# A Gram matrix made of two float32r products instead of one float32 product, with new lists of loads and order

## The chip, the cores and the metric

The program runs on all 8 cores of one Trainium2 chip; each core computes 8 of the 64 graphs, and no core waits for another. The metric is the device time of the slowest core in microseconds (us). Of an execution that was recorded by the profiler there are also the span of each core (first to last instruction) and the granted clock of TensorE.

The engines are called as the profile calls them: PE (TensorE, matmul), PEld (its weight loads), DVE (VectorE), ACT (ScalarE), POOL (GpSimd) and SP (SyncE, which only issues the loads and stores).

## The reference, cut to what matters

Four layers of graph networks on 64 graphs of 128 nodes with 256 features. Each layer is `x = x + layer(relu(layernorm(x)))`:

```python
x = x + L0(h, adj, mask)   # soft-maxed scalar weights: w = q . (adj @ k), L = softmax(w) * v
x = x + L1(h, adj)         # adj * exp(q k^T), normalised by rows, times v
x = x + L2(h, adj)         # adj * exp(leaky(tanh(s_i + s_j))), normalised by rows, times h w
x = x + L3(h, adj)         # hypergraph convolution, twice

def hypergraph_conv(x, adj, W, b):
    H  = (adj != 0)                       # 128 x 128, zeros and ones
    w  = adj[:, 0, :]                     # the first row of adj
    Dn = 1 / (H @ w)                      # 0 where H @ w <= 0
    Be = 1 / H.sum(over nodes)            # 0 where the sum is 0
    return Dn * (H @ (Be * (H^T @ (x @ W^T)))) + b

y = hypergraph_conv(layer_norm(relu(hypergraph_conv(x, adj, W1, b1))), adj, W2, b2)
```

`H diag(Be) H^T` is the same 128 x 128 matrix in both convolutions: the Gram matrix G. It is computed once for each graph, with one more column that gives `H @ w`. It depends on adj alone, so it can be computed at any time ahead of layer 3.

## The kernel before, in words

**Tiling.** A core's 8 graphs are 4 pairs, numbered 0 to 3. A pair's features are one tile of 128 nodes x (2 graphs x 256). Tiles carry the pair's number (`H_0`, `adm_2`), or the number of a buffer where there are only two (`has_0`, `has_1` for pairs 0 and 2, 1 and 3). psum has four tiles of two banks; a pair uses its own.

**Order.** Each engine has one instruction stream. `program(engine)` walks through a list of names written out by hand in `ORDER`: `gram.2` is the step `gram` for pair 2. Within an engine the steps run strictly in this order; between engines they wait on semaphores. A name with a digit belongs to that layer (`turn0`, `rstd2`). SP's loads have no list in the kernel before; they stand one after the other in the code.

**Layer 0, the head of the program.** PE first computes `m0`, a product of the two halves of the weights wqk0 (512 KB, tile `raw_0`). Then for each pair: `turn0` transposes the normalised features (four transposes against `ident`), `gather0` multiplies them with the adjacency, which POOL has multiplied with the mask and 1/std before (step `masked`, tile `adm`). `vecs` and `m1` are products of the weights wqk1 (513 KB, `raw_1`) for layer 1: `vecs` multiplies bias columns with them, nine products of one column in two rows of the order, `m1` has 257 columns. `project0_a` and `project0_b` need high and low parts of m0 and of the weights wv0 (256 KB): ACT makes the high part of wv0 (`hi_wv0`, L415), POOL the low part (`lo_wv0`, L303).

**Two kinds of products.** `product` (L855) multiplies whatever pairs of operands it is given, into one psum region, one after the other. With float32 operands the trace shows each matmul as two. Where it matters the kernel uses float32r operands: a number is split in a high part (rounded to float32r) and a low part (the rest), and three products are summed: low x high, high x low, high x high.

**The Gram matrix.** DVE makes `has` (adj != 0, with its column sums `cnt` in the same instruction) and `binv` (maximum with 1 at L767, then reciprocal at L769). POOL's step `scaled` makes `bhas` = has x binv (L375, a pair at a time) and copies the first row of adj into its last column (L377). PE's `gram` multiplies has with bhas, one float32 product of 128 x 129 for each graph. ACT takes it out of psum (`gram_out`), DVE makes Dn of it (`deg`), later `scaleG`.

**Other steps of POOL** that the prediction names: `rstd` (L309, the power -0.5 of the variance, for each layer and pair), `full1` (L313, hT = hT_hi + hT_lo, 128 x 512), `xv` (L399, features plus a row of biases, 128 x 512; its tile is called `xb`), `lo_w2` (L303). `rstd2.0` is read by `s2.0` on DVE (L808), whose result is transposed on PE in `turn_s.0`.

**Loads** are issued by SP in this order before: wqk0 (512 KB), the two halves of x of pair 0 (128 KB each), cols (12 KB), adjT of pair 0 (128 KB), wqk1 (513 KB), wv0 (256 KB), x of pair 1 (256 KB), adjT of pair 1 (128 KB), then the rest.

Of the kernel before, what the change touches and what calls it, by code (L numbers as in the profile page):

```python
# [21 lines left out]
ORDER = {  # L22
    "tensor": """
        m0 turn0.0 gather0.0 vecs m1 project0_a.0 turn0.1 gather0.1 project0_b.0 project0_a.1 turn_w.0
        project0_b.1 turn0.2 turn_soft.0 gather0.2 turn0.3 gather0.3 turn_w.1 project0_a.2 project0_b.2
# [2 lines left out]
        scores1.1 values1b.1 bw2 mix1.2 turn2.0 values1a.2 average1.1 scores1.2 values1b.2 turn1.3 hidden2.0
        gram.3 turn_s.0 average1.2 turn2.1 mix1.3 values1a.3 average2.0 scores1.3 values1b.3 turn2.2 turn_D.0
        hidden2.1 average1.3 turn_s.1 hidden2.2 gather.0 average2.1 turn_s.2 turn2.3 first_0.0 first_1.0  # L30
        turn_D.1 hidden2.3 average2.2 turn_s.3 second_b.0 turn_D.2 gather.1 second_a.0 average2.3 first_1.1
        gather.2 turn_sq.0 turn_D.3 first_0.1 first_0.2 gather.3 first_1.2 second_b.1 second_a.1 first_0.3
# [4 lines left out]
        stats0.0 aggr0.0 eps0.0 neg0.0 has.0 lo_m0 lo0.0 stats0.1 aggr0.1 eps0.1 has.1 neg0.1 stats0.2 binv.0
        aggr0.2 eps0.2 binv.1 stats0.3 lo0.1 aggr0.3 eps0.3 neg0.2 w0_b.0 w0_a.0 lo_m1 neg0.3 wrow.0 w0_a.1
# [24 lines left out]
    "gpsimd": """
        bqk rstd0.0 masked.0 lo_wv0 rstd0.1 masked.1 rstd0.2 rstd0.3 scaled.0 scaled.1 masked.2 masked.3 xv.0
        lo_wv1 rstd1.0 beta rstd1.1 full1.0 gamma rstd1.2 scaled.2 full1.1 xv.1 full1.2 rstd1.3 rstd2.0 lo_w2
        scaled.3 lo_w31 rstd2.1 xv.2 full1.3 xv.3 lo_w32 rstd2.2 rstd3.0 rstd2.3 xb.0 xb.1 rstd3.1 xbh.0 xb.2
        rstd3.2 sqsum.0 rstd3.3 xbh.1 xbh.2 rstd_h_b.0 rstd_h_a.0 xb.3 sqsum.1 sqsum.2 rstd_h_b.1 rstd_h_a.1
# [1045 lines left out]
```

## Time and profile before

| | us |
|---|---|
| runs shown | 107.39, 110.54, 106.25; median 107.39 |
| the profiled execution, its own time | 105.61 |
| its span, slowest core (the eight: 102.4 to 103.5) | 103.5 |
| PE busy | 97.0 (94%) |
| DVE busy | 83.1 (80%) |
| ACT busy | 72.5 (70%) |
| POOL busy | 69.7 (67%) |

An engine's busy time is the sum over its instructions; what is missing from the span are waits and issue. PE overlaps matmuls that follow each other, so the pitch of its matmuls (from start to start) is shorter than what the profile gives as the duration of one. In a timeline a row that stands for several instructions (x4) gives the start of the first, and the time from there to the end of the last. A bracket at the end of such a row is idle time of the engine just before it, with what ended it.

### The profile page before, as it was taken

What the parts mean: (1) busy time and instruction counts of PE and PEld (TensorE: products, weight loads), DVE (VectorE), ACT (ScalarE), POOL (GpSimd) and SP (SyncE); (2) the same over time, 40 slices, a digit from 0 to 9 for tenths busy, and PEclk for the clock granted to TensorE, in tenths of its full rate; (3) what the DMA queues carried; (4) which work ended last, traced back from release to release, by engine and by line L of the source; (5) the groups of instructions that cost most, each with busy time, mean ns of one, the idle gap of its engine ahead of it and who ended that gap; (6) DMA issues with size and microseconds to landing.
All of it is one profiled execution on the core that took longest, in us unless ns stands there. A gap on an engine that the chain in (4) does not pass through costs nothing.

```text
span 103.5 us, 2262 instructions; the slowest of 8 cores (102.4 to 103.5 us)
## 1 busy us (share of the span) xinstructions
PE 97.0 (94%) x656; PEld 87.8 (85%) x656; DVE 83.1 (80%) x385; ACT 72.5 (70%) x181; POOL 69.7 (67%) x91
## 2 busy tenths in 40 slices
PE   6996799999999999999999999999999999999960
PEld 6974778767788999999999997998999999999920
DVE  0153398999889998999999999999989728878990
ACT  4034537488546858999985899999999999990000
POOL 4043273938997979599799611948694998779720
PEclk9999999999999999999999999999999999999998
DMA  2888999830000000000000000000000000000225
GB/s 35 289 226 238 322 341 186 274 160 24 0 0 3 0 3 0 10 0 0 0 0 6 0 0 0 0 0 3 6 0 3 0 0 0 6 0 13 89 101 203
DMA packets 3583, 6.57 MB, mean 64 GB/s; under 512 B 498, under 2 KB 1778, under 8 KB 3572
## 3 DMA queue, kind: packets, MB, share of 16 engines
q1 hardware_dynamic: 3572, 6.44, 20.5%
q8 instruction: 5, 0.08, 0.3%
q14 instruction: 6, 0.05, 0.2%
HBM read 5.39 MB, written 1.05 MB: 62 GB/s over the span
## 4 chain that ended last, share of the span: by engine, by line
PE 76%; DVE 9%; DMA 8%; issue 2%; SPq 2%; DVEq 0%
PE psum L855 68%; DMA raw<-in_wqk_dram 8%; PE psum L851 7%; DVE XA L662 1%; DVE H L657 1%; DVE XA L796 1%; DVE wrow L746 1%; PE psum L989 1%; DVE stats L596 1%; DVE hT L730 0%; DVE var L648 0%; DVE hT L645 0%; DVE m_lo L672 0%; SPq L257 0%; SPq L262 0%
## 5 line engine op out<-in xcount | busy, mean ns | idle before, releaser
L309 POOL TENSOR_TENSOR rstd<-var,minus_half 128x2 f32<-128x2 f32 x16 | 11.5, 723 | 12.4 <-DVE var L609 12.2
L628 DVE TENSOR_TENSOR hT_lo<-psum,hT_hi 128x512 fp32r<-128x512 f32 x16 | 10.8, 676 | 2.4 <-ACT hT_hi L580 2.3
L431 ACT ACTIVATE H<-XA,nmr 128x256 f32<-128x256 f32 x16 | 7.2, 500 | 6.9 <-DVE nmr L615 6.9
L441 ACT ACTIVATE hT_hi<-psum 128x512 fp32r<-128x512 f32 x12 | 7.2, 598 | 4.6 <-PE psum L851 4.6
L855 PE MATMUL psum<-pw_lo,hidden_hi 128*128 128x258 f32 x32 | 9.6, 300 | 0.1
L855 PE MATMUL psum<-hT_lo,pw_hi 128*128 128x256 f32 x32 | 9.5, 298 | 0.0
L855 PE MATMUL psum<-pw_hi,hidden_lo 128*128 128x258 f32 x32 | 9.1, 283 | 0.0
L855 PE MATMUL psum<-pw_hi,hidden_hi 128*128 128x258 f32 x32 | 9.0, 282 | 0.0
L855 PE MATMUL psum<-hT_hi,pw_lo 128*128 128x256 f32 x32 | 9.0, 280 | 0.0
L855 PE MATMUL psum<-hT_hi,pw_hi 128*128 128x256 f32 x32 | 8.9, 279 | 0.0
L855 PE MATMUL psum<-vy,eb 128*128 128x257 f32 x32 | 8.6, 390 | 0.1
L851 PE MATMUL psum<-ident,H 128*128 128x128 f32 x48 | 7.3, 275 | 0.0
L855 PE MATMUL psum<-mv_lo,hT_hi 128*128 128x512 f32 x16 | 7.0, 438 | 0.1
L471 ACT ACTIVATE hidden_hi<-psum,cols 128x256 fp32r<-128x256 f32 x16 | 6.7, 483 | 0.0
L460 ACT ACTIVATE raw<-psum,cols 128x256 f32<-128x256 f32 x16 | 6.7, 486 | 0.1
L636 DVE TENSOR_TENSOR hidden_lo<-raw,hidden_hi 128x512 fp32r<-128x512 f32 x8 | 6.1, 760 | 0.7 <-ACT raw L460 0.5
L851 PEld LDWEIGHTS psum<-ident,H 128*128 128x128 f32 x48 | 5.6, 140 | 1.3 <-issue 0.5
L313 POOL TENSOR_TENSOR hT<-hT_hi,hT_lo 128x512 f32<-128x512 f32 x4 | 5.3, 1332 | 1.9 <-DVE hT_lo L628 1.9
L596 DVE BATCH_NORM_STATS2 stats<-XA 128x6 f32<-128x256 f32 x14 | 5.2, 415 | 1.7 <-DMA XA<-in_x_dram 1.6
L399 POOL TENSOR_TENSOR xb<-XB,rows 128x512 f32<-128x512 f32 x4 | 5.3, 1316 | 1.9 <-DVE XB L753 1.9
L855 PEld LDWEIGHTS psum<-pw_lo,hidden_hi 128*128 128x128 f32 x32 | 6.0, 189 | 0.4 <-issue 0.3
L855 PE MATMUL psum<-mv_hi,hT_hi 128*128 128x512 f32 x16 | 6.3, 395 | 0.0
(169 smaller groups left out, 364.0 us busy)
## 6 DMA issues: line engine op xcount, KB each, us to landing
raw<-in_w_dram SPq DMA_DIRECT2D x2, 512.0 KB, 11.7
out_dram<-XA SPq DMA_DIRECT2D x4, 256.0 KB, 2.1
XA<-in_x_dram SPq DMA_DIRECT2D x3, 256.0 KB, 8.4
raw<-in_wqk_dram SPq DMA_DIRECT2D x1, 513.0 KB, 7.8
raw<-in_wqk_dram SPq DMA_DIRECT2D x1, 512.0 KB, 3.8
adjT<-in_adjT_dram SPq DMA_DIRECT2D x4, 128.0 KB, 7.7
wv<-in_wv_dram SPq DMA_DIRECT2D x2, 256.0 KB, 7.8
adj<-in_adj_dram SPq DMA_DIRECT2D x1, 512.0 KB, 11.0
```

What stands on the lines that cost most here:

```text
L309: gp.tensor_tensor(rstd[g][:, :], var[g][:, :], minus_half[:, :], ALU.pow).then_inc(s_ln[g], 1)
L313: gp.tensor_tensor(hT[g][:, :, :, :], hT_hi[g][:, :, :, :].bitcast(F32), hT_lo[g][:, :, :, :].bitcast(F32), ALU.add).then_inc(s_full, 1)
L399: gp.tensor_tensor(xb[g][:, :, :], XB[g][:, :, :], wide(bv_bc), ALU.add).then_inc(s_xv, 1)
L431: last = sc.activation(H[g][:, b, :], X[l][g][:, b, :], ACT.Relu, bias=nmr[g][:, b:b + 1])
L441: sc.activation(hT_hi[g][:, :, :, :], quarters(g, A), ACT.Copy).then_inc(s_hi[l], 1)
L460: last = sc.activation(hidden[g][:, k, :, :], src[:, i, :, :], ACT.Relu, bias=b1_col[:, k:k + 1])
L471: last = sc.activation(hidden_hi[g % 2][:, k, :, :], src[:, i, :, :], ACT.Relu, bias=b1_col[:, k:k + 1])
L596: last = v.bn_stats(stats[g][:, b, :], src[:, b, :])
L628: v.tensor_tensor(hT_lo[g][:, :, :, :].rearrange("p c b n -> p (c b n)"), flat(g, A), hT_hi[g][:, :, :, :].bitcast(F32).rearrange("p c b n ...
L636: v.tensor_tensor(hidden_lo[g % 2][:, half, :, :], hidden[g][:, half, :, :], hidden_hi[g % 2][:, half, :, :].bitcast(F32), ALU.subtract).t ...
L851: return nc.tensor.transpose(dst, src, ident[:, :])
L855: last = mm(dst, a, b, start=(i == 0), stop=(i == len(terms) - 1))
```

## The change

The Gram step of a pair was, for each of its two graphs, one float32 product `has^T x bhas` of 129 columns. It is now, for each graph, two float32r products: `has` is stored as float32r (zeros and ones), and `bhas` comes in two parts, `bhas_lo` and `bhas_hi`. They are made of a high and a low part of `binv` and, for the column of the degree, of the first row of adj. The width is 130 instead of 129: the last column stands twice. POOL's step `scaled` thus has a cast of binv, two casts of the column, three subtractions and two multiplications of 128 x 2 x 128, instead of one multiplication and one copy. `gram_out` leaves the double column out.

The order lists of all engines are new. SP has a list of its own now, and its loads another order. Other steps have the same instructions as before.

```diff
 ORDER = {
+    "sync": """
+        x_a wqk0 x_b cols x.1 adjT.0 wqk1 adjT.1 wv0 x.2 mask_rows x.3 adjT.2 adjT.3 adj wv1 w2 rows w32 w31
+    """,
     "tensor": """
-        m0 turn0.0 gather0.0 vecs m1 project0_a.0 turn0.1 gather0.1 project0_b.0 project0_a.1 turn_w.0
+        m0 turn0.0 gather0.0 turn0.1 m1 gather0.1 vecs project0_a.0 project0_b.0 project0_b.1 turn_w.0
...
-        has = [sb(f"has_{s}", [P, PAIR, P]) for s in range(2)]
-        bhas = [sb(f"bhas_{s}", [P, PAIR, P + 1]) for s in range(2)]
+        has = [sb(f"has_{s}", [P, PAIR, P], F32R) for s in range(2)]
+        bhas_hi = [sb(f"bhas_hi_{s}", [P, PAIR, P + 2], F32R) for s in range(2)]
+        bhas_lo = [sb(f"bhas_lo_{s}", [P, PAIR, P + 2], F32R) for s in range(2)]
+        binv_hi, binv_lo = each("binv_hi", [P, PAIR], F32R), each("binv_lo", [P, PAIR], F32R)
...
-            sp.dma_start(raw[0][:, :], wqk0_in).then_inc(s_wqk0, 16)
-            sp.dma_start(XA[0][:, 0, :], x[0][:, 0, :]).then_inc(s_x[0], 16)
...
+            for step, g in program("sync"):
+                if step == "x" and g > 0:
+                    sp.dma_start(XA[g][:, :, :], x[g]).then_inc(s_x[g], 16)
+                if step == "x_a":
+                    sp.dma_start(XA[0][:, 0, :], x[0][:, 0, :]).then_inc(s_x[0], 16)
...
                 if step == "scaled":
...
-                    gp.tensor_tensor(bhas[g % 2][:, :, 0:P], has[g % 2][:, :, :],
-                                     binv[g][:, :].unsqueeze(2).broadcast_to([P, PAIR, P]), ALU.mult)
-                    gp.tensor_copy(bhas[g % 2][:, :, P], adjT[g][:, :, 0]).then_inc(s_bhas, 1)
+                    gp.tensor_copy(binv_hi[g][:, :], binv[g][:, :])
+                    for column in (P, P + 1):
+                        last = gp.tensor_copy(bhas_hi[g % 2][:, :, column], adjT[g][:, :, 0])
+                    last.then_inc(s_bhas, 1)
+                    pool.wait_ge(s_bhas, 3 * g + 1)
+                    gp.tensor_tensor(binv_lo[g][:, :], binv[g][:, :], binv_hi[g][:, :].bitcast(F32), ALU.subtract)
+                    for column in (P, P + 1):
+                        last = gp.tensor_tensor(bhas_lo[g % 2][:, :, column], adjT[g][:, :, 0],
+                                                bhas_hi[g % 2][:, :, P].bitcast(F32), ALU.subtract)
+                    last.then_inc(s_bhas, 1)
+                    gp.tensor_tensor(bhas_hi[g % 2][:, :, 0:P], has[g % 2][:, :, :].bitcast(F32),
+                                     binv_hi[g][:, :].bitcast(F32).unsqueeze(2).broadcast_to([P, PAIR, P]), ALU.mult)
+                    pool.wait_ge(s_bhas, 3 * g + 2)
+                    gp.tensor_tensor(bhas_lo[g % 2][:, :, 0:P], has[g % 2][:, :, :].bitcast(F32),
+                                     binv_lo[g][:, :].bitcast(F32).unsqueeze(2).broadcast_to([P, PAIR, P]), ALU.mult
+                                     ).then_inc(s_bhas, 1)
...
                 if step == "gram_out":
                     act.wait_ge(s_G_mm, g + 1)
-                    sc.activation(G[g][:, :, :], flat(g, B, PAIR * (P + 1)).rearrange("p (b n) -> p b n", b=PAIR),
+                    sc.activation(G[g][:, :, :], flat(g, B, PAIR * (P + 2)).rearrange("p (b n) -> p b n", b=PAIR)[:, :, 0:P + 1],
                                   ACT.Copy).then_inc(s_G, 1)
...
                 if step == "gram":
-                    pe.wait_ge(s_bhas, g + 1)
+                    pe.wait_ge(s_bhas, 3 * g + 3)
                     pe.wait_ge(s_X[1], g + 1)
                     for b in range(PAIR):
-                        last = product(flat(g, B)[:, b * (P + 1):(b + 1) * (P + 1)],
-                                       [(has[g % 2][:, b, :], bhas[g % 2][:, b, :])])
+                        last = product(flat(g, B)[:, b * (P + 2):(b + 1) * (P + 2)],
+                                       [(has[g % 2][:, b, :], part[g % 2][:, b, :]) for part in (bhas_lo, bhas_hi)])
                     last.then_inc(s_G_mm, 1)
```

PE, the head of the program before: `raw_0` are the weights wqk0, `raw_1` wqk1, `mv0_lo` and `hT_hi_0` the operands of project0_a of pair 0.

```order
L855 MATMUL psum_3<-raw_0 128x256 x4
L851 MATMUL psum_0<-ident,H_0 128x128 x4
L855 MATMUL psum_0<-H_0,adm_0 128x256 x2
L855 MATMUL psum_2<-cols,raw_1 128x1 x4
L855 MATMUL psum_2<-bqk,ones 128x1
L855 MATMUL psum_3<-raw_1 128x257 x2
L855 MATMUL psum_2<-raw_1 128x257 x2
L855 MATMUL psum_0<-mv0_lo,hT_hi_0 128x512
```

The same place after the change:

```order
L877 MATMUL psum_3<-raw_0 128x256 x4
L873 MATMUL psum_0<-ident,H_0 128x128 x4
L877 MATMUL psum_0<-H_0,adm_0 128x256 x2
L873 MATMUL psum_1<-ident,H_1 128x128 x4
L877 MATMUL psum_3<-raw_1 128x257 x2
L877 MATMUL psum_2<-raw_1 128x257 x2
L877 MATMUL psum_1<-H_1,adm_1 128x256 x2
L877 MATMUL psum_2<-cols,raw_1 128x1 x4
L877 MATMUL psum_2<-bqk,ones 128x1
L877 MATMUL psum_0<-mv0_lo,hT_hi_0 128x512
```

turn0.1 (`ident,H_1`) now stands ahead of the products of wqk1, m1 ahead of vecs, and gather0.1 (`H_1,adm_1`) between them, ahead of the first project0_a.

SP's loads before, from the first:

```order
L259 DMA raw_0<-in_wqk0_dram 128x1024
L260 DMA XA_0<-in_x_dram 128x256
L261 DMA XA_0<-in_x_dram 128x256
L262 DMA cols<-in_cols_dram 128x24
L257 DMA adjT_0<-in_adjT_dram 128x256
L264 DMA raw_1<-in_wqk1_dram 128x1026
L265 DMA wv0<-in_wv0_dram 128x512
L254 DMA XA_1<-in_x_dram 128x512
L257 DMA adjT_1<-in_adjT_dram 128x256
```

And after the change:

```order
L261 DMA XA_0<-in_x_dram 128x256
L269 DMA raw_0<-in_wqk0_dram 128x1024
L263 DMA XA_0<-in_x_dram 128x256
L267 DMA cols<-in_cols_dram 128x24
L259 DMA XA_1<-in_x_dram 128x512
L265 DMA adjT_0<-in_adjT_dram 128x256
L271 DMA raw_1<-in_wqk1_dram 128x1026
L265 DMA adjT_1<-in_adjT_dram 128x256
L273 DMA wv0<-in_wv0_dram 128x512
```

The first half of x of pair 0 stands ahead of wqk0, all of x of pair 1 ahead of adjT of pair 0 and of wqk1, and wv0 behind adjT of pair 1.

POOL in the middle of the program before, from rstd of layer 1, pair 2 (`hT_1` is full1.1, `xb_1` xv.1, `rstd_0` here rstd2.0):

```order
L309 TENSOR_TENSOR rstd_2<-var_2,minus_half 128x2
L375 TENSOR_TENSOR bhas_0<-has_0,binv_2 128x2x128
L377 COPY bhas_0<-adjT_2 128x2
L313 TENSOR_TENSOR hT_1<-hT_hi_1,hT_lo_1 128x512
L399 TENSOR_TENSOR xb_1<-XB_1,rows 128x512
L313 TENSOR_TENSOR hT_2<-hT_hi_2,hT_lo_2 128x512
L309 TENSOR_TENSOR rstd_3<-var_3,minus_half 128x2
L309 TENSOR_TENSOR rstd_0<-var_0,minus_half 128x2
L303 TENSOR_TENSOR pw2_lo<-w2,pw2_hi 128x516
L375 TENSOR_TENSOR bhas_1<-has_1,binv_3 128x2x128
L377 COPY bhas_1<-adjT_3 128x2
```

After the change, from scaled.3 on, which directly follows scaled.2 there (rstd1.2, full1.1 and the eight instructions of scaled.2 stand ahead of these rows, in that order):

```order
L384 CAST binv_hi_3<-binv_3 128x2
L386 CAST bhas_hi_1<-adjT_3 128x2 x2
L389 TENSOR_TENSOR binv_lo_3<-binv_3,binv_hi_3 128x2
L391 TENSOR_TENSOR bhas_lo_1<-adjT_3,bhas_hi_1 128x2 x2
L394 TENSOR_TENSOR bhas_hi_1<-has_1,binv_hi_3 128x2x128
L397 TENSOR_TENSOR bhas_lo_1<-has_1,binv_lo_3 128x2x128
L322 TENSOR_TENSOR hT_2<-hT_hi_2,hT_lo_2 128x512
L318 TENSOR_TENSOR rstd_3<-var_3,minus_half 128x2
L421 TENSOR_TENSOR xb_1<-XB_1,rows 128x512
L312 TENSOR_TENSOR pw2_lo<-w2,pw2_hi 128x516
L421 TENSOR_TENSOR xb_2<-XB_2,rows 128x512
L318 TENSOR_TENSOR rstd_0<-var_0,minus_half 128x2
```

Both scaled steps now come ahead of full1.2 (`hT_2`), and xv.1, lo_w2 and xv.2 (`xb_2`) ahead of rstd2.0 (`rstd_0`).

## Rows read from the trace of the kernel before

**Rows 1.** Head of the page: span, and busy time of each engine.

```profile
span 103.5 us, 2262 instructions; the slowest of 8 cores (102.4 to 103.5 us)
...
PE 97.0 (94%) x656; PEld 87.8 (85%) x656; DVE 83.1 (80%) x385; ACT 72.5 (70%) x181; POOL 69.7 (67%) x91
```

**Rows 2.** Stretches of the span: window, its length, then the columns of the first line.

```profile
core 3: us, PE busy (x) PEld busy (x) DVE busy (x) ACT busy (x) POOL busy (x), PEclk, DMA share, GB/s
7.80:10.40 2.60, 1.71 (x9) 1.03 (x7) 0.84 (x2) 1.08 (x2) 0.81 (x2) 1.00 0.88 243
10.40:13.00 2.60, 2.11 (x15) 2.00 (x16) 1.01 (x3) 1.36 (x3) 0.76 (x1) 1.00 0.98 323
40.00:50.00 10.00, 10.00 (x81) 9.74 (x80) 9.63 (x46) 9.60 (x27) 8.64 (x9) 1.00 0.01 2
60.00:70.00 10.00, 9.88 (x75) 9.07 (x74) 9.60 (x47) 9.81 (x28) 4.24 (x4) 1.00 0.00 0
```

**Rows 3.** The chain of waits: start, length, engine or load (us).

```profile
3.06 7.79 DMA raw<-in_wqk_dram
```

**Rows 4.** Timeline of PE, the first 26 us: start, length, instruction, idle time before.

```profile
5.00 2.98 PE L855 MATMUL psum<-raw 128*128 128x256 f32 x8
...
8.87 1.10 PE L855 MATMUL psum<-H,adm 128*128 128x256 f32 x4 [0.46 <-POOL adm L368]
...
10.89 1.05 PE L855 MATMUL psum<-cols,raw 128*128 128x1 f32 x8 [0.92 <-DMA raw<-in_wqk_dram]
11.81 0.36 PE L855 MATMUL psum<-bqk,ones 128*128 128x1 f32 x2
12.03 1.98 PE L855 MATMUL psum<-raw 128*128 128x257 f32 x8
...
15.35 0.63 PE L851 MATMUL psum<-ident,H 128*128 128x128 f32 x4
...
22.01 1.10 PE L855 MATMUL psum<-H,adm 128*128 128x256 f32 x4
```

**Rows 5.** Timeline of ACT: the high part of wv0.

```profile
11.53 0.63 ACT L415 ACTIVATE mv_hi<-wv 128x512 fp32r<-128x512 f32 x1 [2.00 <-DMA wv<-in_wv_dram]
```

**Rows 6.** Timeline of PE: a Gram step and longer products; last, the page's group.

```profile
29.71 0.61 PE L855 MATMUL psum<-bhas,has 128*128 128x129 f32 x4
...
43.52 0.28 PE L855 MATMUL psum<-hT_hi,m_lo 128*128 128x256 f32 x1
43.64 0.28 PE L855 MATMUL psum<-hT_hi,m_hi 128*128 128x256 f32 x1
...
51.01 1.03 PE L855 MATMUL psum<-vy,eb 128*128 128x257 f32 x4
...
L855 PE MATMUL psum<-vy,eb 128*128 128x257 f32 x32 | 8.6, 390 | 0.1
```

**Rows 7.** Timeline of the weight loads: two of float32r in a row.

```profile
30.05 0.19 PEld L855 LDWEIGHTS psum<-mv_lo,hT_hi 128*128 128x128 f32 x1
30.16 0.19 PEld L855 LDWEIGHTS psum<-mv_hi,hT_lo 128*128 128x128 f32 x1
```

**Rows 8.** Timeline of POOL: a scaled step, a masked step, rstd1.2, full1.2.

```profile
18.55 0.61 POOL L375 TENSOR_TENSOR bhas<-has,binv 128x256 f32<-128x256 f32 x1
19.11 0.19 POOL L377 COPY bhas<-adjT 128x2 f32<-128x2 f32 x1
...
20.22 0.61 POOL L368 TENSOR_TENSOR adm<-adjT,mr 128x256 f32<-128x256 f32 x1
...
37.85 0.70 POOL L309 TENSOR_TENSOR rstd<-var,minus_half 128x2 f32<-128x2 f32 x1 [0.47 <-DVE var L609]
...
42.98 1.28 POOL L313 TENSOR_TENSOR hT<-hT_hi,hT_lo 128x512 f32<-128x512 f32 x1 [1.26 <-DVE hT_lo L628]
```

**Rows 9.** DVE: the count's maximum (min/median/max ns); then the timeline, s2.0.

```profile
L767 DVE TENSOR_SCALAR cnt<-cnt x4: 150/160/691, 14.8 to 45.2; 128x2 f32<-128x2 f32 x4
...
50.53 0.16 DVE L808 TENSOR_TENSOR s<-psum,rstd 128x2 f32<-128x2 f32 x1
```

More of the change, by code:

```diff
@@ L28 @@
[L28 to L32, printed above, removed]
@@ L33 @@
-        turn_sq.1 first_1.3 second_a.2 turn_sq.2 scatter_a.0 scatter_b.0 second_b.2 second_a.3 turn_sq.3
-        scatter_a.1 second_b.3 scatter_b.1 scatter_b.2 scatter_a.2 scatter_a.3 scatter_b.3
+        m0 turn0.0 gather0.0 turn0.1 m1 gather0.1 vecs project0_a.0 project0_b.0 project0_b.1 turn_w.0
+        project0_a.1 turn0.2 turn_soft.0 gather0.2 gather0.3 turn0.3 turn_w.1 project0_a.2 project0_b.2
+        turn_soft.1 project0_a.3 turn_w.2 turn1.0 gram.0 gram.1 project0_b.3 mix1.0 turn_soft.2 turn_w.3
@@ new lines @@
+        values1a.0 turn1.1 scores1.0 values1b.0 mix1.1 turn_soft.3 values1a.1 average1.0 scores1.1 turn1.2
+        values1b.1 gram.2 bw2 values1a.2 mix1.2 turn2.0 average1.1 scores1.2 values1b.2 turn1.3 gram.3
+        hidden2.0 average1.2 turn_s.0 mix1.3 turn2.1 values1a.3 average2.0 scores1.3 values1b.3 turn2.2
+        turn_D.0 hidden2.1 average1.3 turn_s.1 hidden2.2 gather.0 turn_s.2 average2.1 first_0.0 turn2.3
+        first_1.0 turn_D.1 average2.2 hidden2.3 turn_D.2 turn_s.3 gather.1 second_b.0 average2.3 first_1.1
@@ L35 @@
+        first_0.1 gather.2 turn_D.3 turn_sq.0 second_a.0 first_1.2 first_0.2 gather.3 second_b.1 second_a.1
+        turn_sq.1 first_1.3 first_0.3 second_b.2 second_a.2 turn_sq.2 scatter_a.0 scatter_a.1 scatter_b.0
+        second_a.3 turn_sq.3 second_b.3 scatter_b.1 scatter_a.2 scatter_b.2 scatter_a.3 scatter_b.3
     """,
     "vector": """
[L37 to L38 removed]
@@ L62 @@
+        square_1.3 hi_h_0.3 square_0.3 scaleH.3
     """,
     "gpsimd": """
[L64 to L67, printed above, removed]
@@ L68 @@
-        sqsum.3 rstd_h_a.2 rstd_h_b.2 xbh.3 rstd_h_a.3 rstd_h_b.3
+        rstd0.0 masked.0 rstd0.1 bqk masked.1 lo_wv0 scaled.0 rstd0.2 masked.2 rstd0.3 masked.3 scaled.1
+        lo_wv1 xv.0 rstd1.0 beta rstd1.1 full1.0 gamma rstd1.2 full1.1 scaled.2 scaled.3 full1.2 rstd1.3 xv.1
+        lo_w2 xv.2 rstd2.0 full1.3 rstd2.1 lo_w31 xv.3 rstd3.0 rstd2.2 xb.0 rstd2.3 lo_w32 xbh.0 rstd3.1 xb.1
+        rstd3.2 sqsum.0 xbh.1 xb.2 rstd3.3 xbh.2 rstd_h_b.0 sqsum.1 rstd_h_a.0 xb.3 sqsum.2 rstd_h_a.1
+        rstd_h_b.1 sqsum.3 rstd_h_b.2 rstd_h_a.2 xbh.3 rstd_h_a.3 rstd_h_b.3
```

93 lines of the change are left out of this document (47 added, 46 removed).

## The prediction

> **What bounds the kernel now.** I read the page's head first: the span is 103.5 us and PE is busy for 97.0 of it [rows 1], so the other engines matter only where PE waits for them. The stretches say where that is [rows 2]: from 40 to 50 us PE has no gap at all, while in the head (7.8 to 10.4 us) it works 1.71 of 2.60 us. The timeline of PE names the gaps of the head [rows 4]: 0.46 us before the first gather0, whose masked adjacency comes from POOL, and 0.92 us before `vecs`, for the weights wqk1, which land at 3.06 + 7.79 = 10.85 us [rows 3]. Later PE hardly stops: it is busy for 9.88 of 10 us from 60 to 70 us [rows 2]. So three things can move the end: what PE does per product, when wqk1 lands, and whether an engine that PE has to wait for gets late.
>
> **The Gram products.** Before, a Gram step is two float32 products, and each shows as two passes of PE: four rows, 0.61 us from the first start to the last end, one short matmul being 0.28 long, so a start every (0.61 - 0.28) / 3 = 0.11 us [rows 6]. Four steps are 16 passes. After, a step is two float32r products for each of two batches: again four matmuls a step, 16 in all. The change lowers PE's time only if a float32r matmul of 130 columns takes less than 0.11 us. No row shows float32r below 256 columns, so I bound it:
> - Below: with 256 columns a float32r matmul starts 0.12 us after the last (43.52, 43.64 [rows 6]). If the columns alone counted, 130 would take 0.12 x 130/256 = 0.06 us, and the change would save 16 x 0.05 = 0.8 us.
> - Above: full float32 takes (1.03 - 0.39) / 3 = 0.21 us a pass of 257 columns, one being 390 ns, and two passes (`vy,eb`, [rows 6]). If a short float32r product lost its speed and paid as much per column, it would take 2 x 0.21 x 130/257 = 0.22 us: 16 x 0.11 = 1.7 us more.
> - Between them stands the weight load, which each matmul has ahead of it. Products of a single column still start (11.81 - 10.89) / 8 = 0.115 us apart [rows 4]: 128 columns of weights set that. That this holds for float32r too is seen where two of its loads follow each other with no long matmul between: 30.05 and 30.16, 0.11 us [rows 7].
>
> I take 0.11 us, since it is the only row with float32r weights, and so **0.0 us** for the Gram products. The lower end needs a faster weight load than any row has.
>
> **The head.** SP's list is new. Ahead of wqk1's end lay 1421 KB; now x of pair 1 (256 KB) stands ahead of it as well. The load ran at 243 to 323 GB/s then [rows 2], so wqk1 lands 0.8 to 1.1 us later, at about 11.8. In exchange PE does turn0.1 before it waits: four transposes, 0.63 us to the last end [rows 4], which at 0.28 for one are some 0.45 us of work. On the core of the profile, where PE waited for wqk1, this gives 0.95 - 0.45 = +0.5 us; where wqk1 was there in time, part of it is slack. I take **+0.4 us**; the ends are -0.4 (nothing lands later, and turn0.1 fills the gap) and +1.1 (turn0.1 brings nothing). Three other edits of the head cost nothing:
> - wqk0 goes from the first place to the second, 0.45 us later. m0 started at 5.00, and the H of pair 0, on which PE's next step waits, needs the second half of x, whose place is unchanged.
> - adjT of pair 0 stands behind the same 256 KB, so the first gather0 starts up to 1 us later, at 9.9. With turn0.1 it is done at 9.9 + 0.9 + 0.45 = 11.25, before wqk1 is there.
> - wv0 has 384 KB more ahead, some 1.4 us: ACT's copy (11.53, 0.63 us [rows 5]) starts at 12.9, POOL's low part (128x512, 1.28 us as in [rows 8]) ends at about 14.9. PE needs it at 11.8 + 1.7 (m1) + 0.9 (gather0.1) + 1.1 (vecs) = 15.5, each from its own row less the overlap of the last matmul [rows 4].
>
> **POOL.** A `scaled` step was 0.61 + 0.19 us, with a little overlap 0.7 [rows 8]. Now it is six small instructions and two products: 6 x 0.19 + 2 x 0.61 = 2.4 us end to end, less their overlap, plus a wait for its own result; I take 2.2, so 4 x 1.5 = 6 us more in all.
> - Pairs 0 and 1: ahead of masked.2 stood two of them (1.4 us), now one (2.2). It ended at 20.22 + 0.61 [rows 8] and is read at 22.01 [rows 4]: 0.8 us later fits.
> - Pairs 2 and 3: here POOL is 8.64 of 10 us busy [rows 2], and both now come before full1.2. From 37.85 the list asks for rstd 0.70, full 1.28, scaled 2.2 and 2.2, full 1.28, rstd 0.70, xv 1.28, the low part of w2 1.28, xv 1.28, rstd2.0 0.70 (all the large ones here are 128x512): 12.9 us, to 50.75. The 1.26 us in which POOL waited at 42.98 is used up. What reads rstd2.0 is s2.0 on DVE, which ran at 50.53 [rows 9], and PE's turn_s.0 stands right behind that. So a slack of some 5 us has become none: 0 to 0.6 us late, I take **+0.1**.
>
> On DVE the row of the count's maximum shows 0.16 us in the middle and 0.69 at worst [rows 9], once, under a POOL instruction. The Trainium skill, "SBUF — State Buffer", section "Who interferes with whom", explains such rows and speaks against this change: DVE and GpSimd share a port pair, and whichever comes second waits for the other's whole instruction. By that rule the 6 us more on POOL would cost DVE perhaps 0.5 us for each further such meeting; off PE's path it changes nothing, and the sum keeps +0.1.
>
> **Sum.** 0.0 + 0.4 + 0.1 = +0.5 us on 105.61 us, the profiled execution's own time (span 103.5 and 2.1 around it), so 106.1. The runs shown are 106.25, 107.39 (the median) and 110.54; the two that lie near the profile average 106.8, and I put the sum on them: **107.3 us**.
>
> **Rivals.**
> - *Short float32r products fall to float32's rate.* Place: the 16 Gram matmuls, each followed on PE by work that has been waiting. Price +1.7, so 106.8 + 0.5 + 1.7 = **109.0**, 2.1% slower. It decides once a start-to-start is above about 0.21 us. For it: all float32r products of this kernel have 256 columns or more, so nothing excludes it. Against it: the weight load alone explains why 256 columns cost 0.12.
> - *POOL becomes the one that PE waits for*, at rstd2.0 and what follows it in the same list. Price: each meeting with DVE as the worst one of [rows 9] costs 0.69 - 0.16 = 0.53 us; three of them ahead of turn_s.0, with no slack left, are 1.6 us, so 106.8 + 0.5 + 1.6 = **108.9**. It decides once POOL is 2 us late. Against it: from 60 to 70 us POOL is idle for 5.8 of 10 us [rows 2], where it would catch up, so the loss could only be paid once.
> - *The columns alone count* (0.06 us): 106.8 + 0.5 - 0.8 = **106.5**, within 2%. Against it: the two loads 0.11 us apart. The Trainium skill, "TensorE: Matmul & The Clock Gate", section "Back-to-back issue gap", has about 81 ns a matmul for a stream of load and matmul at 128 columns; by that figure the saving would be an estimated 16 x 0.03 = 0.5 us and the time 106.8.
> - *The new lists close the gaps*: 0.46 + 0.92 [rows 4] and half as much again in waits that busy PE rows hide are 2.1 us: 106.8 - 2.1 = **104.7**. Against it: wqk1 lands later, not earlier.
> - That the change doesn't do what it says is the forecast itself as far as PE goes: as many matmuls as there were passes.
>
> **Chances.** Forecast 0.50, float32's rate 0.24, closed gaps 0.12, POOL 0.08, columns alone 0.06. About 2% (2.1 us) is what a measurement of this kernel can tell from no change. The first rival lies just beyond it (0.14 of its 0.24), POOL half (0.04), the forecast's tail 0.01: slower 0.19. Half of the closed gaps and a little more: faster 0.07. Within 2%: 0.74. The range takes in the forecast with the runs' spread (106.3 to 108.4), the first rival with some of its own, and the upper half of the closed gaps: 105.4 to 109.7; outside lies about 0.2.
>
> **What would show it.** The Gram group of PE: 16 rows, starts 0.11 us apart (0.06 or 0.22 name a rival). wqk1's landing at 11.8 and project0_a.0 at about 15.5. POOL at 45 to 51 us without idle time, rstd2.0 at about 50, and turn_s.0 waiting little. The forecast is wrong if PE shows waits of more than 0.5 us between 20 and 90 us, or if it has fewer than before.

## The result: 4.8% slower

| | median us | ratio to the kernel before (95%) |
|---|---|---|
| the kernel before | 107.27 | |
| the changed kernel | 110.78 (110.62 to 111.62) | 1.048 (1.040 to 1.057) |

The forecast was 107.3, with a range up to 109.7; the time lies above it. Some executions lose several per cent on one die: the ratios leave them out, as does e7's time below, and without them the kernel before averages 105.8 us and the changed one 111.0. So the change costs 5.1 us, where the forecast had put 0.5 on a base of 106.8. The profiled execution took 111.28 us, with a span of 109.1; before, 105.61 and 103.5 [rows 1]. The head of the page after:

```profile
span 109.1 us, 2286 instructions; the slowest of 8 cores (107.3 to 109.1 us)
...
PE 99.3 (91%) x656; PEld 89.1 (82%) x656; DVE 85.9 (79%) x385; ACT 71.9 (66%) x181; POOL 74.5 (68%) x115
...
PE 58%; DVE 28%; DMA 5%; issue 5%; DVEq 0%; SPq 0%
```

The last line is the share of each engine in the chain that ended last. In the page of the kernel before the same line reads:

```profile
PE 76%; DVE 9%; DMA 8%; issue 2%; SPq 2%; DVEq 0%
```

PE is busy 2.3 us longer and idle 3.3 us longer (5.6 us of span less 2.3), and the chain runs through DVE for 28% of the span instead of 9%. POOL's 4.8 us more of work do not show in the chain at all. Which stretch that is, the same window of both kernels says (columns as in [rows 2]; first before, then after):

```profile
33.00:43.00 10.00, 10.00 (x81) 9.62 (x81) 9.28 (x41) 8.00 (x19) 8.11 (x10) 1.00 0.01 4
```

```profile
33.00:43.00 10.00, 8.37 (x62) 7.55 (x61) 9.76 (x45) 6.45 (x16) 8.01 (x12) 1.00 0.00 1
```

**Where the time goes.** Although the lists differ, there are points at which both kernels have done exactly the same products (the Gram matrix aside). The table compares the end of the last product at such points, in the profiled executions: how much later the slowest core is than the slowest core of the kernel before, and in brackets how much later the mean over the 8 cores is. It is worked out from the traces of all cores; the first line names each point by the start of that product in the kernel before, on the core of its profile.

| point, us | 33.6 | 39.3 | 66.3 | 89.7 | 99.9 (PE's end) |
|---|---|---|---|---|---|
| changed kernel | +1.3 (0.6) | +3.5 (2.7) | +3.6 (2.9) | +5.8 (5.1) | +5.8 (5.1) |
| old Gram, new lists (e1) | +0.5 (0.1) | +2.6 (2.2) | +2.8 (2.4) | +5.0 (4.5) | +5.1 (4.5) |
| 14 warm-ups (e7) | 0.0 (-0.2) | +2.3 (2.0) | +2.5 (2.2) | +4.7 (4.3) | +4.6 (4.3) |
| maximum by columns (e5) | +0.6 (-0.1) | +1.3 (0.7) | +1.5 (0.9) | +3.7 (3.1) | +3.6 (3.0) |
| both causes taken away (e12) | +0.2 (-0.1) | +0.6 (0.2) | +0.7 (0.3) | +1.1 (0.7) | +1.4 (1.0) |

So of the changed kernel's 5.8 us 1.3 come from the head, 2.2 from one place at 34 to 39 us and 2.1 from 66 to 90 us; between these the loss only stays, since PE is the bound there and has no slack to win it back.

**The Gram products.** PE's timeline after, from the fourth row of the first step to the last of the second:

```profile
31.50 0.27 PE L877 MATMUL psum<-bhas_hi,has 128*128 128x130 f32 x1
31.61 0.28 PE L877 MATMUL psum<-bhas_lo,has 128*128 128x130 f32 x1
31.72 0.28 PE L877 MATMUL psum<-bhas_hi,has 128*128 128x130 f32 x1
31.83 0.27 PE L877 MATMUL psum<-bhas_lo,has 128*128 128x130 f32 x1
31.94 0.28 PE L877 MATMUL psum<-bhas_hi,has 128*128 128x130 f32 x1
```

A start every 0.11 us: the float32 pitch of [rows 6]. The 16 of them take some 1.8 us from start to start, as the 16 passes did. The change's main edit is worth nothing on PE.

**The middle.** PE's timeline after; the bracket is its idle time:

```profile
39.62 0.36 PE L877 MATMUL psum<-hT_lo,m_hi 128*128 128x256 f32 x1 [1.44 <-issue]
42.49 1.14 PE L877 MATMUL psum<-vy,eb 128*128 128x257 f32 x4 [0.19 <-DVE eb L811]
...
67.24 1.14 PE L877 MATMUL psum<-vy,eb 128*128 128x257 f32 x4 [0.40 <-DVE eb L837]
73.54 0.36 PE L877 MATMUL psum<-pw_lo,hT_hi 128*128 128x258 f32 x1 [0.39 <-DVE hT_lo L650]
...
95.48 0.36 PE L877 MATMUL psum<-pw_lo,hidden_hi 128*128 128x258 f32 x1 [0.55 <-DVE hidden_lo L658]
```

All are waits for DVE: the first, whose releaser the view does not name, waits for `hT_lo` of pair 1, which ended at 39.52. DVE was late there for four products, each far above its usual duration. DVE's timeline:

```profile
34.43 1.86 DVE L789 TENSOR_SCALAR cnt<-cnt 128x2 f32<-128x2 f32 x1
...
38.85 0.67 DVE L650 TENSOR_TENSOR hT_lo<-psum,hT_hi 128x512 fp32r<-128x512 f32 x1
...
39.61 0.14 DVE L789 TENSOR_SCALAR cnt<-cnt 128x2 f32<-128x2 f32 x1
...
41.08 1.36 DVE L811 TENSOR_TENSOR eb<-ea,adjT 128x256 f32<-128x256 f32 x1
...
47.03 0.39 DVE L811 TENSOR_TENSOR eb<-ea,adjT 128x256 f32<-128x256 f32 x1
...
70.57 1.39 DVE L837 TENSOR_TENSOR eb<-ea,adjT 128x256 f32<-128x256 f32 x1
...
92.94 2.39 DVE L658 TENSOR_TENSOR hidden_lo<-raw,hidden_hi 128x512 fp32r<-128x512 f32 x2
```

And POOL's at the same times:

```profile
34.37 1.91 POOL L361 TENSOR_TENSOR raw<-raw,cols 128x1024 f32<-128x1024 f32 x1
...
40.87 1.28 POOL L322 TENSOR_TENSOR hT<-hT_hi,hT_lo 128x512 f32<-128x512 f32 x1
...
70.38 1.30 POOL L428 TENSOR_TENSOR xb<-xb,XA 128x512 f32<-128x512 f32 x1
...
93.02 1.76 POOL L405 TENSOR_TENSOR squares<-squares 128x512 f32<-128x512 f32 x1 [0.64 <-ACT squares L501]
```

The count's maximum takes 1.86 us at 34.43 and 0.14 us at 39.61. At 34.43 POOL's product of gamma had begun 0.06 us before; it ended at 36.28, DVE's maximum at 36.29. Each of the four starts inside a POOL instruction and ends 0.01 to 0.55 us after it: DVE waited for all that was left of that instruction (for `hidden_lo` it is the second of the two that the row holds). In the mean over the cores these stretched rows of DVE add up to about 5 us, against about 2 us before, where the longest maximum took 0.69 [rows 9].

The order within DVE's list matters as well. In the kernel before, `hT_lo` of pair 1 came ahead of the maximum, which then held up nothing that PE was waiting for:

```profile
35.75 0.65 DVE L628 TENSOR_TENSOR hT_lo<-psum,hT_hi 128x512 fp32r<-128x512 f32 x1
...
36.71 0.69 DVE L767 TENSOR_SCALAR cnt<-cnt 128x2 f32<-128x2 f32 x1
```

In the changed list the maximum stands ahead of it.

**The head.** After, on the profile's core:

```profile
7.17 3.78 PE L877 MATMUL psum<-raw 128*128 128x256 f32 x8 [1.96 <-DMA raw<-in_wqk_dram]
10.74 1.06 PE L873 MATMUL psum<-ident,H 128*128 128x128 f32 x4
11.60 1.72 PE L877 MATMUL psum<-H,adm 128*128 128x256 f32 x4
```

m0 starts at 7.17 and not at 5.00 [rows 4], because wqk0 landed late: at 6.5 us in the mean over the cores, where it had been at 5.0; half of x of pair 0 now stands ahead of it. (With wqk0 in the first place again, e6 below, it lands at 5.0 us, and m0 starts at 5.82 us at the latest.) The four-row products of gather0.0 take 1.72 us instead of 1.10 [rows 4], and m0's passes start 0.43 us apart, where on core 3 they start 0.22 us apart: PE is on its slow clock. On the profile's core the record of the granted clock begins only at 12.99 us, with 1.00; the clock had not come up before. It came up late on cores 0, 6 and 7 too (9.4 to 13.0 us); in the kernel before it was up by 7.2 us on all cores but one (9.5 us). On cores 1, 2 and 4 it had come up by 4.4 us and fell again, as on core 1, where PE had also been idle for 1.96 us just before (columns as in [rows 2]):

```profile
4.20:7.60 3.40, 1.45 (x9) 1.18 (x9) 0.06 (x1) 0.00 (x0) 0.00 (x0) 1.00 0.82 282
7.80:11.00 3.20, 3.18 (x10) 2.17 (x9) 2.50 (x17) 2.18 (x5) 1.52 (x3) 0.50 0.72 224
11.40:16.00 4.60, 4.60 (x30) 4.18 (x29) 3.13 (x14) 2.34 (x5) 3.41 (x9) 1.00 1.01 327
```

A clock of 0.50 is the 1.2 GHz level, 1.00 the 2.4 GHz level. On core 1 it fell after PE's idle time and came back while PE worked. wqk1, on which the prediction put the head, did not bind on the profile's core: PE waited for nothing between m0 and the first project0_a, which started at 17.22. (On core 3, whose clock was up from 5.5 us on, PE did wait 1.05 us for it.)

### The profile page after: what moved, and what is told of

It reads as the page before. It is cut to its first block, busy times and chain, and to the rows that moved or that the text cites. A ratio compares the mean times of both kernels' runs of the same rounds, so it can differ in the third digit from the quotient of the medians.

```text
span 109.1 us, 2286 instructions; the slowest of 8 cores (107.3 to 109.1 us)
## 1 busy us (share of the span) xinstructions
PE 99.3 (91%) x656; PEld 89.1 (82%) x656; DVE 85.9 (79%) x385; ACT 71.9 (66%) x181; POOL 74.5 (68%) x115
## 3 DMA queue, kind: packets, MB, share of 16 engines
HBM read 5.39 MB, written 1.05 MB: 59 GB/s over the span
## 4 chain that ended last, share of the span: by engine, by line
PE 58%; DVE 28%; DMA 5%; issue 5%; DVEq 0%; SPq 0%
PE psum L877 52%; PE psum L873 6%; DMA raw<-in_wqk_dram 5%; DVE stats L618 2%; DVE hT_lo L650 2%; DVE XA L684 2%; DVE cnt L789 2%; DVE hidden_lo L658 2%; DVE eb L837 1%; DVE XB L775 1%; DVE XB L848 1%; DVE eb L811 1%; DVE var L670 1%; DVE H L679 1%; DVE hT L667 1%
## 5 line engine op out<-in xcount | busy, mean ns | idle before, releaser
L877 PE MATMUL psum<-raw 128*128 128x256 f32 (+1 forms) x16 | 5.7, 517 | 2.0 <-DMA raw<-in_wqk_dram 2.0
L877 PEld LDWEIGHTS psum<-vy,eb 128*128 128x128 f32 x32 | 5.5, 190 | 2.1 <-DVE eb L837 1.0
L405 POOL TENSOR_TENSOR squares<-squares 128x512 f32<-128x512 f32 x4 | 5.8, 1456 | 1.5 <-ACT squares L501 1.5
L873 PEld LDWEIGHTS psum<-ident,H 128*128 128x128 f32 x48 | 6.2, 149 | 0.8 <-issue 0.2
L445 ACT ACTIVATE H<-XB,nmr,rstd 128x256 f32<-128x256 f32 x8 | 4.4, 593 | 3.2 <-DVE nmr L643 3.2
```

The source lines that it names most:

```text
L405: gp.tensor_tensor(sq[:, 0:2, :, :], sq[:, 0:2, :, :], sq[:, 2:4, :, :], ALU.add).then_inc(s_sqsum, 1)
L445: last = sc.activation(H[g][:, b, :], X[1][g][:, b, :], ACT.Relu, bias=nmr[g][:, b:b + 1], scale=rstd[g][:, b:b + 1])
L873: return nc.tensor.transpose(dst, src, ident[:, :])
L877: last = mm(dst, a, b, start=(i == 0), stop=(i == len(terms) - 1))
```

## The experiments

Theory A: the new lists put four DVE products under long POOL instructions, and PE waits behind them. Theory B: the longer `scaled` steps on POOL are the loss. Theories D and E are about the head: by D the late start of m0 and the slow clock are what costs, by E the later loads. Each kernel was timed in turn with the kernel before on the same chip, in 3 rounds (e11 and e12 in 5).

### Lists or Gram: e1 and e2

e1 has the change's lists and loads with the float32 Gram, e2 the lists and loads of before with the new Gram and its `scaled` step.

> The lists and loads of the change, with the float32 Gram product and the short scaled step of before. Theory A (the new lists put four DVE instructions under long POOL instructions, and PE waits for DVE behind them; with the late wqk0 that is the whole loss): still slow, 109.5 to 111, and the count's maximum at about 33 us still takes 1.8 us, as nothing ahead of it changes but one scaled step. Theory B (the 6 us more on POOL are the loss): back to about 108, as only the head's 1 us is left.

> The lists and loads of before, with the two float32r products and the long scaled step of the change. Theory A: 107 to 108, with the 16 Gram matmuls 0.11 us apart as the 16 passes were; the meetings of DVE and POOL may fall elsewhere, some 0.5 us either way. Theory B: about 110, since POOL has the same 6 us more to do.

e1: 111.11 us, ratio 1.041 (1.031 to 1.052). The lists and loads alone make nearly all of the loss, and the maximum takes 1.76 us with the short `scaled` step too:

```profile
33.69 1.76 DVE L774 TENSOR_SCALAR cnt<-cnt 128x2 f32<-128x2 f32 x1
```

Theory B falls for the changed kernel. But e2 did not come out as either theory said: 113.37 us, ratio 1.062 (1.050 to 1.074). PE's timeline shows one long wait, and POOL's what is late:

```profile
25.98 1.96 PE L878 MATMUL psum<-H,adm 128*128 128x256 f32 x4 [2.67 <-issue]
```

```profile
20.08 0.18 POOL L385 CAST binv_hi<-binv 128x2 fp32r<-128x2 f32 x1
...
22.16 0.18 POOL L385 CAST binv_hi<-binv 128x2 fp32r<-128x2 f32 x1
...
25.27 0.61 POOL L378 TENSOR_TENSOR adm<-adjT,mr 128x256 f32<-128x256 f32 x1
```

In the old list both scaled.0 and scaled.1 stand ahead of masked.2; with 2 us and more for each, `adm` of pair 2 is made at 25.9 and PE waits 2.7 us for it. (1.5 of the 5 us by which it is late were lost ahead of scaled.0 on this core.) The products after that run slowly, 1.96 us for four, and the granted clock shows it, from 26.1 to 29.4 us:

```profile
26.10:29.40 3.30, 3.30 (x10) 2.71 (x11) 0.28 (x4) 1.40 (x3) 3.07 (x3) 0.50 0.02 5
```

The first Gram step ends 3.9 us later in the mean over the cores, and the spans are 5.5 us longer; the cause of the remaining 1.6 us stays open. So the new Gram costs nothing on PE, but its work on POOL needs another place in the list, which the change gave it. The list that made room also made the meetings.

### One meeting away: e3 and e5

e3 leaves the maximum out (the reciprocal reads the count); e5 makes it in two instructions of one column:

```diff
-v.tensor_scalar(cnt1[g][:, :], cnt[g][:, :], 1.0, None, ALU.max)
+for b in range(PAIR):
+    last = v.tensor_scalar(cnt1[g][:, b:b + 1], cnt[g][:, b:b + 1], 1.0, None, ALU.max)
```

> The changed kernel without the maximum of the count with 1 (the reciprocal reads the count itself; every count is at least 1 here). Theory A: the 1.86 us of that instruction go from DVE, PE's wait of 1.5 us ahead of the second turn of layer 1 goes with them, and the time falls to about 109.3. Theory B: no change, 110.8, as POOL has as much to do. A third theory, C (DVE simply has too much ahead of that place in its list, and the long instruction only fills a wait): less than 0.4 us.

> The changed kernel with the maximum of the count (128x2) done as two instructions of one column each, the same numbers. In the traces no DVE instruction of one column (var, nmr, deg) ever waited for POOL, while the 128x2 one did. Theory A: the two take some 0.2 us together, PE's wait of 1.5 us before the second turn of layer 1 is gone, and the time is 109.5, as without the maximum. If the stretch depends on the moment and not on the form, one of the columns takes 1.7 us and the time stays at 110.8.

e3: 109.76 us, ratio 1.026 (1.010 to 1.042); e5: 109.19 us, 1.027 (1.016 to 1.038). That is 2% of the 4.8% in one instruction of two columns. In e5 the maximum starts 0.06 us into the same POOL instruction as in the changed kernel, and does not wait (DVE first, then POOL):

```profile
33.71 0.20 DVE L790 TENSOR_SCALAR cnt<-cnt 128x1 f32<-128x1 f32 x2
...
44.92 0.39 DVE L813 TENSOR_TENSOR eb<-ea,adjT 128x256 f32<-128x256 f32 x1
```

```profile
33.65 1.89 POOL L361 TENSOR_TENSOR raw<-raw,cols 128x1024 f32<-128x1024 f32 x1
...
44.91 1.56 POOL L322 TENSOR_TENSOR hT<-hT_hi,hT_lo 128x512 f32<-128x512 f32 x1 [0.50 <-DVE hT_lo L650]
```

The second rows show the other outcome: at 44.9 both start within 0.01 us, DVE takes its usual 0.39 us, and POOL's instruction 1.56 instead of 1.28: this time POOL waited.

### Does the form decide: e4 and e9

e4 writes the four products as a scalar-tensor-tensor instruction with a neutral first operation (the maximum then reads the count twice); e9 has the maximum by columns, and the other three as a reducing instruction (both shortened):

```diff
-v.tensor_tensor(eb[g], ea[g], adjT[g], ALU.mult)
+v.scalar_tensor_tensor(eb[g], ea[g], 1.0, adjT[g], ALU.mult, ALU.mult)                  # e4
+v.tensor_tensor_reduce(out=eb[g], in0=ea[g], in1=adjT[g], ..., accum_out=spare[:, g:g + 1])  # e9
```

> The changed kernel with four products of DVE (the count's maximum, the two products of ea and adjT, the low part of hidden) written as a scalar-tensor-tensor instruction with a neutral first operation, so that all lists and all of POOL's work stay. Theory A, if that form does not wait for POOL, as the rows of other such instructions suggest: the longest of them falls from 1.86 to some 0.5 us, PE's waits for DVE from 3.9 to some 1 us, and the time to about 108. Theory A, if that form waits as well: unchanged rows of 1.1 to 1.9 us, 110.8. Theory B: 110.8 or slower, as the form itself takes a little longer.

> The changed kernel with the lists as they are, the maximum by columns, and the products of ea and adjT and the low part of hidden written as the tensor-tensor-reduce form, which also sums (or takes the maximum of) its output into a spare column. The instruction of this form that stands in the kernel took 0.40 us for 128x256 and was not longer under POOL in any of 17 starts, though it reads psum. Theory A, and the form decides: no DVE instruction is stretched by more than 0.1 us, PE's waits for DVE after the first Gram step fall from 4.2 to about 1 us, the time to about 107.8. If the memory decides and not the form (an instruction that reads and writes SBUF alone waits): the three long rows of 1.4 to 1.8 us stay, and the time is that of the maximum by columns alone, 109.2.

e4: 111.56 us, ratio 1.044 (1.031 to 1.056); e9: 109.5 us, 1.034 (1.029 to 1.039). Neither form helps. DVE in e4, and in e9:

```profile
34.80 1.85 DVE L789 SCALAR_TENSOR_TENSOR cnt<-cnt 128x2 f32<-128x2 f32 x1
```

```profile
39.19 1.36 DVE L816 CUSTOM_DVE_ANT_0 eb<-ea,adjT 128x256 f32<-128x256 f32 x1
```

So for a product of two operands in SBUF none of these three forms helps. In the traces of before and after, over all cores, a DVE instruction started inside a POOL instruction (0.05 us after its start or later, 0.4 us or more before its end) 2,353 times. Only 41 of them were more than 0.04 us above the median of their kind: `eb` 16 times, `hidden_lo` 12, `cnt` 12, `wrow` once. `eb` and `hidden_lo` read two operands from SBUF; `cnt` and `wrow` are TENSOR_SCALAR instructions that read one, of two columns and more. With one operand the form does matter: the statistics of the layer norms (128x256, one operand in SBUF) met POOL's long products 221 times and were never longer by more than 0.03 us. All 41 stood under POOL products of 256 columns and more; under `rstd` (128x2, 0.7 us) and `rstd_h` (128x1, 0.55 us) the same four did not wait, in 53 meetings. The low part of hT, as long as `hidden_lo` but with one operand in psum, met POOL 72 times and was never longer by more than 0.03 us; nor was `has` (128 columns, with an accumulator), 53 times.

This is what the Trainium skill, "SBUF — State Buffer", section "Who interferes with whom", states: a DVE instruction with two SBUF inputs, or a single-source one in a two-port mode, and a GpSimd instruction that reads SBUF exclude each other for the whole instruction, while one with at most one SBUF input outside those modes does not contend. The Trainium skill, "VectorE: DVE Perf Modes", section "Mode 2×_2P — use both read ports for one tensor", says that such a mode splits an instruction's pattern in half along its outermost dimension. That 128x2 waited 1.7 us and 128x1 not at all fits with that, but no run shows in which mode an instruction ran.

That `rstd`, which reads SBUF as well, made nobody wait is a case in which the runs here are milder than the rule; why, no run shows. In the other order it did wait: over the fourteen profiled executions `rstd` or `rstd_h` began 440 times inside an `eb` or `hidden_lo` that had 0.15 us or more to go, and was longer by more than 0.06 us in 424 of them.

### The head: e6 and e7

e6 puts wqk0 back in the first place of SP's list. e7 has `WARM_UPS = 14` instead of 9.

> The changed kernel with wqk0 back in the first place of SP's list, ahead of the first half of x; x of pair 1 stays where the change put it. Theory D (the late start of m0, and the low clock that follows PE's idle time, cost some 1 us up to the first Gram step): m0 starts at about 5.3 instead of 6.6 us, fewer of its rows are 0.63 us long, the first Gram step ends 0.7 us earlier and the time is about 110.1. Theory E (the head ends with the later loads, whatever m0 does): no change, 110.8.

> The changed kernel with 14 instead of 9 warm-up matmuls of ones, so that PE is busy until wqk0 lands. Theory D: m0 starts as late, but the granted clock is at its high level from then on in all cores, its rows are 0.38 us and not 0.63 long, the first Gram step ends some 0.8 us earlier on the cores that were slow, and the time is about 110. Theory E: no change, 110.8. If the warm-ups run past wqk0's landing on a slow clock, m0 starts later by up to 0.5 us.

e6: 111.5 us, ratio 1.047 (1.040 to 1.054), no gain. On the profile's core (3) the time came back in another place:

```profile
5.82 1.99 PE L877 MATMUL psum<-raw 128*128 128x256 f32 x8 [0.99 <-DMA raw<-in_wqk_dram]
8.66 0.63 PE L873 MATMUL psum<-ident,H 128*128 128x128 f32 x4 [0.85 <-ACT H L453]
10.23 1.19 PE L877 MATMUL psum<-H,adm 128*128 128x256 f32 x4 [0.95 <-POOL adm L377]
```

m0 is early, but H and the masked adjacency are not, so PE idles behind m0, and on this core its clock fell afterwards, to the 1.2 GHz level (columns as in [rows 2]):

```profile
8.00:11.00 3.00, 1.39 (x8) 1.09 (x8) 2.08 (x13) 1.84 (x5) 1.14 (x4) 1.00 0.91 279
11.20:14.40 3.20, 3.20 (x11) 2.74 (x11) 1.98 (x8) 2.33 (x5) 2.13 (x6) 0.50 1.00 307
```

In each of the four executions of 111.3 to 111.6 us the slowest core is one with a mean clock of 0.984. Compared with the changed kernel, the mean over the cores gained 0.8 us up to 33.6 us, the slowest core nothing, and the slowest core is what is timed.

e7: 110.12 and 109.87 us, ratio 1.033 (1.022 to 1.044). m0 starts as late as in the changed kernel, but takes 1.97 us instead of 3.78:

```profile
6.79 1.97 PE L877 MATMUL psum<-raw 128*128 128x256 f32 x8
```

The clock is up by 6.8 us on all its cores and stays up. At 33.6 us its slowest core is level with the kernel before (table above). So it is not wqk0's landing by itself that cost the 1.3 us but PE's idle time in the head, through the clock. How much it costs varies from execution to execution: in seven profiled executions with 9 warm-ups and this head (the changed kernel, e1, e3, e4, e5, e8, e9) the slowest core ends its first Gram step 0.6 to 1.7 us later than the kernel before (30.4 us), in three with 14 (e7, e10, e12) 0.0 to 0.3 us later.

### Moving the meetings: e8, and both causes: e10 and e12

e8 has the maximum by columns and three moves in the lists; e10 is e9 with 14 warm-ups; e12 has the maximum by columns, e8's moves on DVE and for sqsum.2, and a wait in place of the third, with 14 warm-ups (lists shortened):

```diff
-        prow.3 deg.0 p1.0 soft.3                         # DVE's list
+        prow.3 p1.0 deg.0 soft.3
-        xb.3 sqsum.2 rstd_h_a.1 rstd_h_b.1 sqsum.3       # POOL's list
+        xb.3 rstd_h_a.1 rstd_h_b.1 sqsum.2 sqsum.3
-        lo_w32 xbh.0 rstd3.1 xb.1                        # e8 only
+        lo_w32 rstd3.1 xbh.0 xb.1
                 if step == "xbh":
+                    if g == 0:
+                        pool.wait_ge(s_a2, 3)            # e12 only
-WARM_UPS = 9
+WARM_UPS = 14                                            # e10, e12
```

> The changed kernel with the maximum by columns and three steps moved in the lists, so that the four DVE products do not start under a long POOL instruction: p1.0 ahead of deg.0 on DVE, and on POOL xbh.0 behind rstd3.1 and sqsum.2 behind rstd_h_b.1. All work stays. Theory A: DVE's stretched time falls from 4.9 to under 2 us, PE's waits for DVE after the first Gram step from 4.2 to 1.5 us, the time to about 108. Theory B (it is POOL's load as such): 110 to 111. A moved step can meet another one; then the rows show which.

> As e9_reducing_form, with 14 warm-ups. If the two causes (DVE's waits under POOL; the slow head on the slowest cores) are the whole loss and add up, some 3 us and some 1.2 us are gone: 106.6, the time of the kernel before. If something of the longer scaled steps is left in the loss, about 108.

> The changed kernel with both causes taken away as far as lists and waits can: the maximum by columns, p1.0 ahead of deg.0, sqsum.2 behind rstd_h_b.1, POOL's xbh.0 waiting until DVE's a2.2 is done (so that it starts behind that product and not ahead of it), and 14 warm-ups. The two float32r Gram products, the long scaled steps and the order of the loads stay. If DVE's waits under POOL and the slow head are the whole loss: PE's waits after the first Gram step fall to some 1.4 us (1.15 in the kernel before), the first Gram step ends as in the kernel before (30.4 us on the slowest core), and the ratio is 0.99 to 1.01. If the longer scaled steps, the late loads or the new lists themselves cost something more: 1.02 or above.

e8: 108.77 us, ratio 1.019 (1.010 to 1.029), better than all before it, but not the 108 expected: xbh.0, moved away from `eb`, pushed xb.1 onto `hidden_lo` of pair 0, a new meeting of 1.1 us (DVE, then POOL):

```profile
72.46 2.49 DVE L658 TENSOR_TENSOR hidden_lo<-raw,hidden_hi 128x512 fp32r<-128x512 f32 x2
```

```profile
72.68 1.72 POOL L424 TENSOR_TENSOR xb<-XB,rows 128x512 f32<-128x512 f32 x1
```

e10: 108.69 us, ratio 1.026 (1.021 to 1.030), as its three remaining meetings would have it. It differs from e9 in the warm-ups alone, and on the same chip its slowest execution (108.94) is faster than the fastest of e9 (109.36): they gain 0.8 us.

e12: 106.55 us, ratio 1.003 (0.999 to 1.007). No loss that these runs can tell apart is left, with the two float32r products, the long `scaled` steps and the new order of loads all in place. Its wait makes POOL give way (DVE, then POOL):

```profile
38.34 0.42 DVE L815 TENSOR_TENSOR eb<-ea,adjT 128x256 f32<-128x256 f32 x1 [0.30 <-ACT ea L565]
```

```profile
68.11 1.28 POOL L430 TENSOR_TENSOR xb<-xb,XA 128x512 f32<-128x512 f32 x1 [0.64 <-DVE eb L841]
```

POOL stands idle for 0.64 us so that DVE need not wait 1.0. In the mean over the cores DVE's stretched rows fall from about 5 to under 1 us, and PE's idle time from its warm-ups to its end from 5.7 to 2.7 us, against 2.6 before. In the profiled execution e12 is still 1.4 us behind on the slowest core, in the runs as a whole 0.3%: if something remains, these runs don't show what.

### The same forms in the kernel before: e11

> The kernel before with the same forms in place of its five DVE products (count's maximum by columns, ea times adjT twice, the low part of hidden), its lists, loads and Gram products unchanged. Its DVE is stretched by 1.85 us in six places, and PE waits for few of them: 0.3 us faster than the kernel before at most (ratio 0.997 to 1.0). If the form itself is slower, up to 0.5 us slower.

1.001 (0.996 to 1.007): no difference. The kernel before has few meetings that PE waits for, so there is nothing to gain from them there. No version was found that beats it.

## Why the prediction was wrong, step by step

- **Gram products, 0.0 us:** held. The pitch is 0.11 us, and the rivals with 0.06 and 0.22 fell, as did the estimate from 81 ns.
- **Head, +0.4 us:** wrong in mechanism and size. It was put on wqk1 landing later, filled with turn0.1. The edit that mattered was the one costed at nothing, "wqk0 goes from the first place to the second, 0.45 us later". It landed 1.6 us later in the mean over the cores, and PE's idle time brought the slow clock, or kept it: +1.3 us on the slowest core up to 33.6 us, +0.6 in the mean. e7 shows that the idle time and its clock are what costs.
- **POOL's own time, 1.5 us more a step:** nearly held (2.1 us from cast to cast in e2's rows, 0.7 before; POOL is busy 4.8 us longer, not 6), and e1, without it, is nearly as slow. The +0.1 us for rstd2.0 being late for s2.0 did not show: s2.0 ran 4.4 us later than before, at 54.95, but rstd2.0 had ended 0.6 us before it; DVE itself was late by then.
- **DVE and POOL meeting: this step failed.** The text said that such meetings cost 0.5 us each and, "off PE's path it changes nothing". Both halves were wrong: the price, and that no such meeting lies on PE's path. The price was taken from the worst row of before, 0.69 [rows 9]; the wait is in truth the rest of the POOL instruction, up to the 1.28 us of [rows 8] for 512 columns, and 1.9 us for the 1024 of gamma, so the bound stood in the durations of POOL's rows, not in DVE's. And the meetings were tied to the 6 us of new POOL work, while e1 shows that they come from the order: which DVE product stands beside which POOL product. The sum treats DVE as having slack, but before the change it was busy for 9.3 of 10 us at 33 to 43 us, and one wait of 1.7 us ahead of `hT_lo` was enough. The meetings' 0 us in the sum became 2.2 us between 33.6 and 39.3 us and 2.1 us between 66.3 and 89.7 us; e5 takes the first away, and e12, with the steps moved or held back, the others too. The text also gave the rule without its conditions, so it named no product that would meet POOL. The prediction had named its own sign of this, a wait of PE of more than 0.5 us between 20 and 90 us, and it came: 1.44 us at 39.62.
- **The rivals:** *POOL becomes the one that PE waits for* (8 in 100, 108.9 us) had the right kind of event and the wrong place: it is DVE that PE waits for, and the meetings are 1 to 1.7 us long. *Float32's rate* would have given a time nearer to the result, by a mechanism that did not happen.

## What to carry to other kernels

Where lists are written anew, go through them in pairs: for each DVE product with two operands in SBUF (or TENSOR_SCALAR of one, of two columns and more), see which POOL instruction runs beside it, and price a meeting with all that this one has left, not with the longest wait seen so far. A wait of POOL for the DVE product (0.64 us of idle POOL in e12), or a split into single columns, was cheaper here than the meeting. In a head that waits for loads, keep TensorE at work until its first real product can start, and look at the slowest core.

## What the runs showed of the hardware that was not expected

- Two columns in one instruction cost 1.86 us where two instructions of one column cost 0.20 us, at the same place under the same POOL instruction.
- The wait goes either way: where DVE's product starts first, POOL waits (in e8, `xb` starts 0.22 us into `hidden_lo` and takes 1.72 instead of 1.28 us).
- `rstd` and `rstd_h` on POOL made no DVE product wait (0 of 53 meetings), but waited for one that had started before them (424 of 440).
- After 1.96 us of idle time PE's clock fell to 0.50 on core 1 of the changed kernel; after 1.80 us at the same place on core 1 of e5 it did not, and after 1.44 us in the middle (39.62, core 5) the products went on with 0.28 us, at full pace. So an idle time of this length can bring the slow clock, and need not.
